# Expert combine on TensorE with diagonal gates, with output factors made on 16 rows and a store ring of eight

## The edit

The combine becomes two accumulating products per token tile on PE, each with a 128x128 diagonal matrix of gates; GpSimd makes these matrices, 8 in one instruction, at tiles 28, 33, ... 63. All eight groups are loaded at once into memory that lay under `w1s` and the tiles' buffers. The statistics and the normalisation read the sum from PSUM; the sum with x moves from GpSimd to VectorE. The products gb*out_ln_w and gb*out_ln_b are made on 16 rows during attention, written to DRAM and loaded as one broadcast (2 MB) at tile 16, before as 1 MB at tile 20; VectorE adds the second one to x at tiles 30, 32, ... 60. The gates' power moves from tile 45 to tile 18, the ring of results has eight places, and a tile's expert number is read on VectorE at the end of the tile before.

```diff
-        RING = dict(gath=6, scat=6)
-        FACTORS = range(44, 44 + NB)
+        RING = dict(gath=6, scat=8)
+        DIAGONALS = range(28, 28 + 5 * NG, 5)
+        FACTORS = range(30, 30 + 2 * NB, 2)
...
+        yk = work[:, 0:NT * 2 * D].rearrange("p (t k d) -> p t k d", k=2, d=D)
+        outf = sb("outf", [P, NB, 2, D])
+        diag = sb("diag", [P, NT, 2, P])
-        up_bank, down_bank, tile_bank = banks[0:2], (banks[2], banks[6]), banks[4:6]
+        acc_bank, up_bank, down_bank, tile_bank = (banks[3], banks[7]), banks[0:2], (banks[2], banks[6]), banks[4:6]
... sync
+                if b == 6:
+                    sp.wait_ge(S["outb_rdy"], 1)
+                    sp.dma_start(outf_dram, mod_tmp[:, 1]).then_inc(S["f_st"], 16)
-                if j == 20:
-                    sp.dma_start(olw[:], inp["out_ln_w"].partition_broadcast(P)).then_inc(S["f_ld"], 16)
-                    sp.dma_start(olb[:], inp["out_ln_b"].partition_broadcast(P)).then_inc(S["f_ld"], 16)
-                    sp.dma_start(gbb[:], mod_dram[:, GB * D:(GB + 1) * D].partition_broadcast(P)).then_inc(S["f_ld"], 16)
+                if j == 16:
+                    sp.wait_ge(S["f_st"], 16)
+                    sp.dma_start(outf[:], outf_dram.partition_broadcast(P)).then_inc(S["f_ld"], 16)
             for g in range(NG):
-                if g >= 3:
-                    sp.wait_ge(S["acc_rdy"], g - 2)
-                load(g, g % 3)
+                sp.dma_start(yk[:, g * GROUP:(g + 1) * GROUP].rearrange("p t k d -> p (t k d)"), yv[:, g, :]).then_inc(S[f"yk_ld{g // 2}"], 16)
... gpsimd
-                if n == 45:
+                if n == 18:
                     pool.wait_ge(S["f_halves"], 1)
                     pool.wait_ge(S["f_s0"], 1)
                     nc.gpsimd.tensor_tensor(pw[:, :, 1], euler[:], pw[:, :, 0], ALU.pow).then_inc(S["f_s"], 1)
+                if n in DIAGONALS:
+                    t = slice(DIAGONALS.index(n) * GROUP, (DIAGONALS.index(n) + 1) * GROUP)
+                    nc.gpsimd.affine_select(out=diag[:, t].rearrange("p t k m -> p (t k) m"),
+                                            in_=gates[:, t].rearrange("p t k -> p (t k)").unsqueeze(2).broadcast_to([P, 2 * GROUP, P]),
+                                            compare_op=ALU.is_equal, fill=0.0, base=0, pattern=[[0, 2 * GROUP], [-1, P]], channel_multiplier=1).then_inc(S["diag_rdy"], 1)
-                if g >= 2:
-                    pool.wait_ge(S["f_fin"], len(FACTORS))
-                    pool.wait_ge(S["yo_rdy"], g - 1)
-                    xg_ = x_sb[:, (g - 2) * GROUP:(g - 1) * GROUP, :]
-                    nc.gpsimd.tensor_tensor(xg_, xg_, yo[:, g % 2], ALU.add).then_inc(S["out_rdy"], 1)
... scalar
-                    last = nc.scalar.activation(y0[:, g % 2, t, :], yk[:, g % 3, t, 0, :], ACT.Copy, scale=pw[:, g * GROUP + t, 2:3])
-                    last = nc.scalar.activation(yn[:, t, :], acc[:, g % 2, t, :], ACT.Identity, scale=rs4[:, g % 2, t:t + 1], bias=nmr[:, g % 2, t:t + 1])
+                    last = nc.scalar.activation(yn[:, g % 2, t, :], acc_bank[g % 2][:, t * D:(t + 1) * D], ACT.Identity,
+                                                scale=rs4[:, g % 2, t:t + 1], bias=nmr[:, g % 2, t:t + 1])
... vector
+            def expert(n):
+                if n in (0, NA):
+                    dve.wait_ge(S["table_rdy"], 1 + (n == NA))
+                return dve.value_load(exp_i[0:1, n:n + 1], min_val=0, max_val=NE - 1)
+            def output_factors():
+                dve.wait_ge(S["f_ld"], 32)
+                for n in range(2):
+                    last = nc.vector.tensor_tensor(mod_tmp[:, 1, n, :], mod_tmp[:, 0, n, :], mod_rows[:, GB * D:(GB + 1) * D], ALU.mult)
+                last.then_inc(S["outb_rdy"], 1)
                 if n in FACTORS:
-                    output_factors(n - FACTORS[0] + 1, n - FACTORS[0], 1)
+                    xv = x_sb[:, 2 * b:2 * b + 2, :]
+                    tt(xv, xv, outf[:, b, 1:2, :].broadcast_to([P, 2, D]), ALU.add).then_inc(S["f_fin"], 1)
-                    for t in range(GROUP):
-                        last = nc.vector.scalar_tensor_tensor(out=acc[:, g % 2, t, :], in0=yk[:, g % 3, t, 1, :], scalar=pw[:, g * GROUP + t, 3:4],
-                                                              in1=y0[:, g % 2, t, :], op0=ALU.mult, op1=ALU.add)
+            def statistics(g):
+                dve.wait_ge(S["acc_mm"], g + 1)
+                for t in range(GROUP):
+                    last = nc.vector.bn_stats(st4[:, t, :], acc_bank[g % 2][:, t * D:(t + 1) * D])
...
+                ts(ve4[:], mv4[:, g % 2, :, 1], EPS, None, ALU.add).then_inc(S["ve4_rdy"], 1)
+            def result(g):
+                dve.wait_ge(S["yn_rdy"], g + 1)
+                tt(pairs(yg), pairs(yg), outf[:, g * n:(g + 1) * n, 0:1, :].broadcast_to([P, n, 2, D]), ALU.mult).then_inc(S["yo_rdy"], 1)
+                dve.wait_ge(S["yo_rdy"], g + 1)
+                tt(xg_, xg_, yg, ALU.add).then_inc(S["out_rdy"], 1)
+            for g in range(NG + 2):
                 if g < NG:
+                    statistics(g)
+                if g >= 2:
+                    result(g - 2)
                 if g < NG:
+                    shift(g)
... tensor
+            for g in range(NG):
+                pe.wait_ge(S["diag_rdy"], g + 1)
+                pe.wait_ge(S[f"yk_ld{g // 2}"], 32)
+                if g >= 2:
+                    pe.wait_ge(S["yn_rdy"], g - 1)
+                for t in range(g * GROUP, (g + 1) * GROUP):
+                    for k in range(2):
+                        last = mm(acc_bank[g % 2][:, t % GROUP * D:(t % GROUP + 1) * D], diag[:, t, k, :], yk[:, t, k, :], start=k == 0, stop=k == 1)
+                last.then_inc(S["acc_mm"], 1)
```

More of the change, by code:

```diff
@@ L1 @@
+import itertools
 import numpy as np
@@ L156, in build @@
         LAG_U, LAG_D, LAG_S = 2, 3, 5
-        RING = dict(gath=6, scat=6)
-        FACTORS = range(44, 44 + NB)
-        w1s = sb("w1s", [P, NE, FF])
-        xg = sb("xg", [P, RING["gath"], RW])
-        idxr = sb("idxr", [P, RING["scat"]], U32)
[L162 to L169, removed]
+        RING = dict(gath=6, scat=8)
+        DIAGONALS = range(28, 28 + 5 * NG, 5)
+        FACTORS = range(30, 30 + 2 * NB, 2)
+        shapes = dict(w1s=[NE, FF], xg=[RING["gath"], RW], xgT=[3, P], w1c=[3, FF], hid=[2, NC * P], y=[RING["scat"], D])
+        work = sb("work", [P, sum(n * m for n, m in shapes.values())])
+        ends = list(itertools.accumulate(n * m for n, m in shapes.values()))
+        w1s, xg, xgT, w1c, hid, y = [work[:, e - n * m:e].rearrange("p (n m) -> p n m", n=n) for e, (n, m) in zip(ends, shapes.values())]
+        hid = hid.rearrange("p n (c m) -> p n c m", c=NC)
+        yk = work[:, 0:NT * 2 * D].rearrange("p (t k d) -> p t k d", k=2, d=D)
+        idxr = sb("idxr", [P, RING["scat"]], U32)
+        outf = sb("outf", [P, NB, 2, D])
+        diag = sb("diag", [P, NT, 2, P])
+        yn = sb("yn", [P, 2, GROUP, D])
+        pw, gates = sb("pw", [P, NT, 2]), sb("gates", [P, NT, 2])
         ROWS = SPARE + 4 * NE * P
         y_dram = nc.dram_tensor("y_dram", [ROWS, D], F32, kind="Internal").ap()
-        yk = sb("yk", [P, 3, GROUP, 2, D])
-        y0 = sb("y0", [P, 2, GROUP, D])
-        acc = sb("acc", [P, 2, GROUP, D])
+        outf_dram = nc.dram_tensor("outf_dram", [NB, 2, D], F32, kind="Internal").ap()
         st4, mv4, ve4, rs4 = sb("st4", [P, GROUP, 6]), sb("mv4", [P, 2, GROUP, 2]), sb("ve4", [P, GROUP]), sb("rs4", [P, 2, GROUP])
         nmr = sb("nmr", [P, 2, GROUP])
-        yn = sb("yn", [P, GROUP, D]); yo = sb("yo", [P, 2, GROUP, D])
         names = """ld_x0 ld_x ld_qk ld_w ld_c ld_wmod ld_rows ld_ffn ld_b2 set_pool set_dve set_zero low2_ld ld_w1 vec_tp vec_rdy silu_e silu_rdy mod_mm mod_rdy mod_st modb_ld0 modb_ld1 modb_ld2 modb_ld3
@@ L183, in build @@
             oT_mm sq_rdy ms_mm rsln_rdy rs_rdy t1_rdy on_rdy wob_rdy out_mm x1_rdy mv2_rdy rs2ln_rdy ve2_rdy rs2_rdy xn2_rdy xn2T_tp h2T_rdy h3_mm h3_rdy sq3_rdy rs3ln_rdy ve3_rdy rs3_rdy xrow_rdy
-            set_route pad_fill pad_st endrow_rdy bt_rdy oh_rdy rank_mm slot_rdy xs_early xs_late tot_mm table_rdy rb_mm rb_rdy dve_chain
-            f_ld f_halves f_s0 f_s pw_rdy f_fin outb_rdy
+            set_route pad_fill pad_st endrow_rdy bt_rdy oh_rdy rank_mm slot_rdy xs_early xs_late table_rdy rb_mm rb_rdy dve_chain
+            f_ld f_st f_halves f_s0 f_s pw_rdy f_fin outb_rdy
             idxr_rdy gath0 gath1 gath2 gath3 gath4 gath5 tile_tp xgT_rdy w1c_rdy up_mm hid_rdy down_mm y_rdy
-            scat0 scat1 scat2 scat3 scat4 scat5
-            yk_ld0 yk_ld1 yk_ld2 y0_rdy acc_rdy st4_rdy mv4_rdy ve4_rdy rs4_rdy nmr_rdy yn_rdy yo_rdy out_rdy out_st""".split()
+            scat0 scat1 scat2 scat3 scat4 scat5 scat6 scat7
+            yk_ld0 yk_ld1 yk_ld2 yk_ld3 diag_rdy acc_mm st4_rdy mv4_rdy ve4_rdy rs4_rdy nmr_rdy yn_rdy yo_rdy out_rdy out_st""".split()
         S = {n: sem(n) for n in names}
@@ L285, in _ @@
```

(108 more changed lines are left out.)

## The computation

```python
routing_weights = softmax(top_k(router_logits, 2))     # two gates a token
h  = gelu((xhat * exp_ln_w + exp_ln_b) @ w1 + b1)       # per expert
eo = h @ w2 + b2
combined = sum_k(routing_weights[k] * eo[selected[k]])
ffn = layernorm(combined) * out_ln_w + out_ln_b
x = x + gb * ffn                                        # gb: one row of 128 per sequence
```

## The kernel as it stood

| | |
|---|---|
| time, median of 3 | 543.85 us (540.89 to 544.29) |
| the profiled execution | 543.48 us, span 541.7 us |
| mean granted clock of PE | 0.891 |
| busy PE / VectorE / ScalarE / GpSimd | 432.5 / 411.3 / 323.0 / 347.3 us |
| 336 to 406 us (tiles) | PE busy 64.3 of 70 us |
| 406 to 444 us (tiles) | PE busy 35.8 of 38 us, VectorE 26.9 |
| 500 to 541.7 us (combine) | PE 0, VectorE 28.4, ScalarE 19.0, GpSimd 17.3 us, clock 0.50 |

### Its profile

The page is one execution under the profiler, slowest core; times in us unless marked ns, Lnnn a source line. Parts: engine busy times, 40 slices in busy tenths (PEclk is TensorE's granted clock), DMA queues, the critical chain, the costliest instruction groups (busy, mean ns, idle before and its releaser), DMA issues.

```text
span 541.7 us, 11832 instructions
## 1 busy us (share of the span) xinstructions
PE 432.5 (80%) x3138; PEld 354.7 (65%) x3138; DVE 411.3 (76%) x1192; ACT 323.0 (60%) x827; POOL 347.3 (64%) x407
## 2 busy tenths in 40 slices
PE   3699999998998997998976779799999989990000
PEld 1476777776776776676765558698999878990000
DVE  3588999999899798999997536746556767643991
ACT  1276788876786784786765446354555534553651
POOL 3757656799898897898764526466744363541443
PEclk9999999999898997998995659899999999996555
DMA  6940000000000000000005012164422111214441
GB/s 158 247 98 2 5 6 7 6 27 23 15 17 25 24 12 22 23 21 22 13 22 177 21 44 74 50 164 103 111 68 73 54 48 57 67 36 165 122 131 58
DMA packets 36032, 32.73 MB, mean 60 GB/s; under 512 B 7004, under 2 KB 29904, under 8 KB 35968
## 3 DMA queue, kind: packets, MB, share of 16 engines
q1 hardware_dynamic: 29696, 21.44, 15.2%
q0 software_dynamic: 4320, 9.22, 5.0%
q10 hardware_dynamic: 1952, 1.32, 0.9%
HBM read 19.50 MB, written 12.46 MB: 59 GB/s over the span
## 4 chain that ended last, share of the span: by engine, by line
PE 37%; DVE 21%; POOL 19%; issue 11%; DMA 5%; ACT 3%; DVEq 2%; ACTq 1%; POOLq 0%; SPq 0%
PE sa_ps L1560 8%; POOL xe_dram L374 5%; PE sa_ps L1338 4%; DMA y_dram<-y,idxr 4%; PE bank L1570 4%; PE sa_ps L1570 4%; POOL lgs L409 2%; POOL A_sb L381 2%; PE bank L1477 2%; PE bank L1493 2%; DVE z L1008 2%; PE bank L1410 2%; POOL xn L460 2%; PE bank L1411 1%; PE bank L1551 1%
## 5 line engine op out<-in xcount | busy, mean ns | idle before, releaser
L726 ACT ACTIVATE hid<-sa_ps,bt_sb 128x128 f32<-128x128 f32 x284 | 81.2, 368 | 76.6 <-PE sa_ps L1560 75.5
L470 POOL DMA_INDIRECT y_dram<-y,idxr x71 | 69.0, 972 | 68.1 <-DVE y L1179 30.2
L374 POOL DMA_INDIRECT xe_dram<-xrow,slot x64 | 71.7, 1120 | 23.8 <-issue 12.4
L1560 PE MATMUL sa_ps<-xgT,w1c 128*128 128x128 f32 x568 | 80.8, 287 | 0.8 <-DVE w1c L1160 0.2
L1560 PEld LDWEIGHTS sa_ps<-xgT,w1c 128*128 128x128 f32 x568 | 71.1, 197 | 3.1 <-ACT hid L726 1.9
L1154 DVE SCALAR_TENSOR_TENSOR idxr<-xg,bt_sb 128x1 uint32<-128x1 f32 x71 | 15.6, 220 | 45.6 <-issue 25.1
L1338 PE MATMUL sa_ps<-Px,wvT 64*128 64x128 f32 (+1 forms) x288 | 43.5, 351 | 3.9 <-DVE Px L1064 3.7
L1338 PEld LDWEIGHTS sa_ps<-Px,wvT 64*128 64x128 f32 x288 | 35.4, 201 | 14.1 <-DVE Px L1064 9.2
L1570 PE MATMUL sa_ps<-w2s,hid 128*128 x288 | 39.7, 282 | 5.4 <-DVE y L1179 4.2
L409 POOL TENSOR_TENSOR lgs<-lgs,rsum 128x256 f32<-128x256 f32 x32 | 30.1, 960 | 20.1 <-DVE rsum L1024 20.1
L1570 PEld LDWEIGHTS sa_ps<-w2s,hid 128*128 128x128 f32 x288 | 35.3, 193 | 6.9 <-issue 6.1
(11 more groups left out here) (261 smaller groups left out, 1126.0 us busy)
## 6 DMA issues: line engine op xcount, KB each, us to landing
xg<-xe_dram SPq DMA_DIRECT2D x71, 69.5 KB
yk<-y_dram SPq DMA_DIRECT2D x8, 512.0 KB, 3.6
w1s<-in_w SPq DMA_DIRECT2D x1, 2048.0 KB, 9.8
out<-x_sb SPq DMA_DIRECT2D x8, 256.0 KB, 2.3
y_dram<-y,idxr POOLq DMA_INDIRECT x71
modb<-mod_dram SPq DMA_DIRECT2D x16, 64.0 KB, 2.9
xe_dram<-xrow,slot POOLq DMA_INDIRECT x64
gbb<-mod_dram SPq DMA_DIRECT2D x1, 1024.0 KB, 7.5
```

Source lines behind the costliest of these rows:

```text
L374: nc.gpsimd.indirect_dma_start(xe_dram, bass.IndirectOffsetOnAxis(slot[:, 4 * batch + column:4 * batch + column + 1], 0), xrow[:, tile, :] ...
L470: nc.gpsimd.indirect_dma_start(y_dram, bass.IndirectOffsetOnAxis(idxr[:, n % RING["scat"]:n % RING["scat"] + 1], 0), y[:, n % RING["scat"] ...
L726: last = nc.scalar.activation(hid[:, n % 2, c, :], up_bank[n % 2][:, c * P:(c + 1) * P], ACT.Gelu, bias=bt_sb[:, bass.ds(e, 1), B1 - FF + c])
L1560: last = mm(up_bank[n % 2][:, c * P:(c + 1) * P], w1c[:, n % 3, c * P:(c + 1) * P], xgT[:, n % 3, :], start=True, stop=True)
```

## Measured

New time over old: 0.965, so faster.

| | before | after |
|---|---|---|
| time, median of 10 runs | 542.51 us | 524.02 us (521.57 to 526.88) |
| ratio, 95% interval | | 0.965 (0.962 to 0.968) |
| the profiled execution, span | 543.48 us, 541.7 us | 521.45 us, 519.6 us |
| first weight copy of the tile loop | 321.53 us | 319.44 us |
| from there to the last weight copy | 160.67 us | 147.23 us |

The forecast was 528 us. The last three lines split the 22.1 us between the two spans into 2.1, 13.4 and 6.6 us. The split is worked out from the starts of the weight copies in the two timelines and the spans, so it holds for one execution of each kernel.

What follows compares the result with a forecast made beforehand. The prediction took VectorE's factor work and GpSimd's power to hold the late tiles, and a ring of product, statistics, power and normalisation to pace the combine. 543.85 - 15.5 (11 + 1.5 + 3) gave about 528 us, 8 in 10 between 519 and 537.

Steps and rivals of the forecast that it cites:

- Tiles 44 to 70 at the pace of the others: Tile loop, last 26 tiles: at 2.0 us each they take 52 us instead of 62.8, 11 us saved.
- two disturbances: Tile loop after 419.42 us: VectorE makes output factors for 16 tiles, and GpSimd's power of 5.63 us holds back the stores.
- 1.0 us more for each of 16 tiles: Tile loop before the change: VectorE's output factors cost each of 16 tiles 1.0 us over the undisturbed 2.0 us.
- The ring against the larger broadcast: Tile loop: the 2 MB broadcast's delay to row loads, counted against the ring of eight's saving, leaves 0 to 3 us gain.
- way to a slower end: Broadcast and early power stall tiles near 350 to 370 us by 12 us, cold products add 5: about 550 us; slower 0.03.
- The combine: Behind the tile loop: eight groups at 3.3 or 4.2 us instead of 4.54 gain 9 or 3 us; 3 us net taken.
- waiting for two groups' loads: Start of the combine: this wait gives 2 to 3 us of the gain back.
- VectorE beside GpSimd: Combine before: VectorE's weighted sum alone takes 2.14 us a group beside GpSimd's addition; without these VectorE has about 3.2 us.

## Review

### Why the prediction was right

**The outcome.** The kernel went from 542.5 to 524.0 us, and three parts of nearly equal size made it. The output factors taken out of the expert tiles are worth about 7 us: alone they brought 543.35 to 536.41 us. The ring of eight for stores is worth 6 to 8 us: alone it brought 544.15 to 537.54 us, and the change without it took 532.41 us. The combine on PE is worth 6 to 7 us: with the old combine put back the change took 531.16 us. About half of this third part is that the last addition has left GpSimd, as told below. Put together the three come to a little more than the 18.5 us, within what the single figures vary. The range of 519 to 537 us held the time; the point of 528 was 4 us too high. The sum behind it was 11 us for tiles 44 to 70, 1.5 for the tiles before and 3 for the combine; by the traces these are 10.8, 2.7 and 6.6. The first was understood. That the other two erred on the same, harmless side was luck: the second is a difference of two terms that were both misjudged, and in the third a cause was missing.

**Tiles 44 to 70 at the pace of the others: right, 11 us forecast, 10.8 measured.** VectorE's weight copies of tiles 44 and 70 lay 62.8 us apart before and 52.0 after. The reading behind it was that undisturbed tiles of the same loop take 2.0 us, so that whatever is left of the extra work on VectorE fits. It did: one addition of 0.43 us on every second tile did not slow the loop. The forecast named two disturbances, VectorE's factor work and GpSimd's power, and gave no share to either. With the factors alone changed, the same stretch still took 55.8 us, because the power of 5.5 us on GpSimd held the stores back and VectorE idled 3.98 us for one to land. So the factor work was about 7 of the 11 us. Most of the rest is that stall, and either of two parts of the change removes it: with the ring of eight beside the factors the stretch took 53.2 us, and in the change with a ring of six, where the power runs early, 53.1. The last 1 us is no more than two traces of the same loop differ by (52.0 and 53.0). The forecast's 1.0 us more for each of 16 tiles was too high (they took 2.77 us, so 0.77 more), but its 11 us did not rest on it.

**The ring against the larger broadcast: the net was right, 1.5 us forecast and 2.7 measured over tiles 0 to 44, and the two terms in it were both mis-sized.** The forecast set the delay from the 2 MB broadcast against what the ring of eight saves and took 0 to 3 us of gain. The ring was taken as a small help. In fact the power at tile 18, and less so the broadcast of 2 MB at tile 16, are dear where the ring has six places: in the change with a ring of six, tiles 0 to 44 took 104.8 us, 6.9 more than the 97.9 before, and with eight places 95.2. With the factors alone changed, where the broadcast is there and the power still late, they took 98.8 us, 0.9 more than before. In the kernel before, the ring alone gained 1.9 us in these tiles (96.0). The forecast's way to a slower end (these two stalling the early tiles by 12 us) was thus real in its mechanism, about half as large, and was switched off by the ring of eight alone. How far back the store lies whose place is taken again decided here whether a late store was felt: with six places VectorE waited 16.4 us in sum for stores to land, with eight 4.8 us. In the kernel before, eight places took these waits from 20.3 to 0.6 us, of which its loop became 4.6 us shorter.

**The combine: the direction was right, 3 us forecast, 6.6 measured from the last weight copy to the end.** A group was to take 3.3 us with PE at its high clock or 4.2 at the low one, and the net of 3 us was taken between them. PE ran at the high one, 0.96 of full speed from the third group on, with eight products in 2.02 us, and a group took 3.46 us against 4.54, with VectorE busy for 2.85 us of it, where the forecast had 3.2. Only the first two groups' products, behind 8.6 us of waiting for the loads, ran mostly at the low clock of 0.50. At the high pace eight groups would gain 8.6 us, but before, only the later groups took 4.54: the first two steps between the statistics of one group and the next took 2.76 and 3.57 us, ahead of GpSimd's first addition. The forecast's 2 to 3 us for waiting for two groups' loads came out: from the last bias addition of the tile loop to the first statistics it is 9.56 us before and 12.24 after, 2.7 more. The rows of the kernel before are the last bias addition, the first statistics, a weighted sum of an early group, GpSimd's first addition to x and its last:

```profile
488.02 0.29 DVE L1179 TENSOR_TENSOR y<-sa_ps,bt_sb 128x128 f32<-128x128 f32 x1 [1.63 <-PE sa_ps L1570]
...
497.58 0.87 DVE L1293 BATCH_NORM_STATS2 st<-acc 128x6 f32<-128x128 f32 x4
...
502.74 1.13 DVE L1283 SCALAR_TENSOR_TENSOR acc<-yk,pw,y 128x128 f32<-128x128 f32 x4
...
506.45 1.28 POOL L556 TENSOR_TENSOR x_sb<-x_sb,yo 128x512 f32<-128x512 f32 x1
...
532.97 1.26 POOL L556 TENSOR_TENSOR x_sb<-x_sb,yo 128x512 f32<-128x512 f32 x1 [1.35 <-DVE yo L1308]
```

The Trainium skill, page "TensorE: Matmul & The Clock Gate", Part 1, names the same two levels, 1.2 GHz for an idle PE and 2.4 GHz for a busy one; the trace agrees, with 0.50 while PE waits for the loads and 0.96 in the combine's later part.

**What the prediction lacked: the closing time of GpSimd, 3.2 us.** Up to the last addition the combine gained 4.3 us by the trace, reckoned from the last bias addition of the tile loop (46.2 us before, 41.9 after), against the 3 forecast. Another 3.2 us lie behind it: before, the execution ended 7.47 us after the last addition, after the change 4.23 us. Together that is 7.5 us, of which 1.0 went between the last weight copy and the last bias addition (5.8 us before, 6.8 after; what made this was not tried), so that 6.6 are left. The end hangs on GpSimd, whose closing drain ends 7.2 us after its last instruction. Before, that instruction was the last addition itself; now it is the last power, which runs 3.2 us ahead of the end of the last addition, so that most of the closing time passes beside other work. One fill of 128x2 elements on GpSimd, put behind the last addition, took this back: the execution then ended 7.6 us after the last addition instead of 4.2, its last drain 7.2 us after the fill, and the median rose from 524.02 to 526.82 us. The Trainium skill, page "Runtime: NRT & Kernel Launch", section "The ~15µs preamble/postamble breakdown", lists a barrier of about 1.5 us after the kernel in which all engines are waited for; no run here shows that barrier by itself. What the traces show is a drain of GpSimd alone, inside the span, that is longer.

**VectorE beside GpSimd: right.** Before, four weighted sums took 2.14 us in the groups in which GpSimd added to x at the same time, and 1.13 us in the first three groups, in which it did not. The change took both away. The Trainium skill, page "GPSIMD Engine Reference", section "8. Key points", says that the two engines share their paths to SBUF and contend when a VectorE instruction reads two inputs there; the trace agrees, with 1.13 against 2.14 us. What is left of it is small: the power of a group takes 1.38 us beside VectorE's multiplication and addition of another group and 1.0 us in the first two groups, without them. That the overlap in time is the cause is read from which groups were slow; no run moved the addition alone.

**What is not the change's.** The tile loop began 2.1 us earlier in the trace after than in that before. In the traces of the other kernels it began anywhere from 318.2 to 323.2 us, with attention almost the same in all (some make the factors on 16 rows there). The kernel before with the ring of eight has the very attention of the kernel before and began its loop at 318.98 us, 2.6 us earlier. In the last sequences of attention the same eleven matmul records took 2.87 us in the trace before and 1.52 after: PE's granted clock there was 0.50 in one and 1.00 in the other. The two rows, before and after, from the chain that ended last:

```profile
308.20 2.87 PE sa_ps L1338 x11
```

```profile
308.09 1.52 PE sa_ps L1339 x11
```

These 2 us are thus put down to the single execution, and they are more than half of what the spans' 22.1 us have over the medians' 18.5; what sets the clock there was not tried.

### What to carry to other kernels

Read the pace of a loop from its undisturbed passes, and take what the disturbed ones cost over it as the gain of removing the disturbance; but look for each stall which of several things holds it, since a ring two places deeper removed as much here (6.6 us) as the work taken off the engine (6.9 us). Moving a slow instruction or a large transfer earlier is free only as far as the ring behind it covers it. At the end of a kernel look at every engine's closing instruction: an engine that is slow to close, as GpSimd was here with 7.2 us, should have its last instruction early, and a last addition can go to another.

### What the runs showed of the hardware that was not expected

GpSimd's closing drain took 7.2 us after the engine's last instruction in the traces of all eight kernels (in three of them that instruction ended at 512.18, 517.50 and 534.23 us and the drain at 519.4, 524.7 and 541.4). VectorE's drain, in the kernel after, was done 0.1 us after its last addition (514.7 + 0.73 against 515.37 us). A power of 128x32 elements on GpSimd took 5.5 us, one of 128x4 elements 1.0 us. PE's granted clock was 0.96 over the six later groups of the combine, though PE waited for ScalarE ahead of each (2.18 us before one of them).
